# A quantized attention and LoRA kernel: the order of all five engines and the choice of PSUM banks computed by one list scheduler at build, instead of by fixed delays behind TensorE's order

### What does this kernel compute?

```python
x  = hidden_states                       # (2, 1024, 512)
xn = layernorm(x)
q, k, v = dequant_matmul(xn, qw_q/k/v, scales)   # 32 query heads, 8 key/value heads of 128
q, k = rope(q), rope(k)
attn = softmax(mask(q @ k.T / sqrt(128)))        # causal
ctx  = attn @ v
attention = dequant_matmul(ctx, qw_o, scales_o)
logits  = xn @ W_router.T                # 8 experts, 2 kept
ffn  = xn @ W_base.T + b_base + 2 * lora(xn, combine(top2(softmax(logits))))
out  = x + attention + ffn
```

### What does the change do?

A function `plan` takes the nominal order of TensorE's steps and builds the order of all five queues at once. For each engine it keeps one queue per kind of item, in which items keep their order; `awaited` lists what an item needs, `wanted` by when it is wanted (the nominal time of the TensorE step that uses it, less a slack), and tables give durations and DMA landing times. Again and again the engine that can start something first starts, among its items that can start within 0.03 us of the first, the one that is wanted most. TensorE's steps may run ahead of the furthest behind of their kinds by 1.0 us of nominal time (`AHEAD`); links of a chain that has begun are free of that bound. A bank is chosen when a step is placed. A projection, output or value-row step is begun only when one bank more than it needs would be free (`SPARE`). The letter patterns are the same as before, under more names. `begins`, `behind`, `weights_due`, `ring_places` and `AFTER` are gone, and each engine's program walks through its list. No instruction's form changes.

```diff
-AFTER = {
-    "SP sums": 5.7,
...
-    "DVE squares": 2.6,
-}
...
+def seconds(step):
+
+    kind = step[0]
+    if kind == "scores":
+        return 3 * sum(max(0.109, 0.4435e-3 * n) for n in (min(step[3] + 1, MOVED) * P, (step[3] + 1 - MOVED) * P) if n > 0)
+    if kind == "values":
+        return 3 * max(0.109, 0.4435e-3 * (HALF - max(0, step[4] - 4 * step[3]) * P))
...
+TAKES = {"low": 0.62, "square": 0.63, "inverse": 0.12, "norm": 0.99, "add": 0.67, "linear": 0.67, "row": 0.61, "terms": 2.3,
...
+LANDS = {"sums_out": 2.6, "sums_in": 3.6, "out": 1.9, "in": 7.5, "load": 4.0, "x_row": 3.4, "store": 4.4, "parked_y": 8.0, "last_rows": 8.0,
...
+AHEAD, SPARE, CROWDED = 1.0, 1, 6.0
+SLACK = {"high": 2.0, "low": 1.2, "max": 3.5, "exp": 2.5, "far": 16.0, "inverse": 9.0, "norm": 1.2, "rescale": 0.8, "terms": 6.5,
+         "sum": 4.5, "split": 3.0, "read": -5.0, "value": -3.0, "context": 3.0, "context_low": 2.0, "moved": 3.0, "moved_low": 2.0, "weight": 12.0}
+
+
+def plan(steps):
...
+    def room(step):
+        n = 2 if step[0] == "scores" and step[3] >= 4 else 1
+        free = [bank_free(m) for m in range(BANKS)]
+        late = sorted(free)[n + SPARE - 1] if SPARE and step[0] in ("project", "output", "rows_v") else 0.0
+        now = clock["PE"]
+        best = min(range(BANKS - n + 1), key=lambda lo: (max(now, *free[lo:lo + n]), max(now, free[lo - 1]) if lo else 1e9, max(free[lo:lo + n])))
+        return max(max(free[best:best + n]), late), best, n
+
+    def best_of(e):
+        found = []
+        tops = [(c, of[heads_at[e][c]]) for c, of in queues[e].items() if heads_at[e][c] < len(of)]
+        if e == "PE" and tops:
+            far = min(at_us[s] for _, s in tops) + AHEAD
+        for c, op in tops:
+            if e == "PE" and at_us[op] > far and (chain(op) not in places or op[0] == "values"):
+                continue
+            t = ready(e, op)
+            if t is None:
+                continue
+            if e == "PE" and chain(op) not in places and op[0] != "values":
+                t = max(t, room(op)[0])
+                if t >= 1e9:
+                    continue
+            found.append((max(t, clock[e]), at_us[op] if e == "PE" else t if e == "SP" else wanted(op), c, op))
+        if not found:
+            return None
+        first = min(x[0] for x in found) + 0.03
+        return min((x for x in found if x[0] <= first), key=lambda x: x[1])
...
-    STEPS = tensor_order()
-    PLACES = ring_places(STEPS)
+    ORDER, PLACES, _ = plan(tensor_order())
+    STEPS = ORDER["PE"]
...
-            for n in range(len(STEPS) + 1):
-                for _, u, h, i in sums[n]:
-                    if i % 4 == 3:
-                        store_sums(u, h, i // 4)
...
+            for kind, *of in ORDER["SP"]:
+                if kind == "sums_out":
+                    store_sums(*of)
+                elif kind == "sums_in":
+                    load_sums(*of)
...
```

More of the change, by code:

```diff
@@ L51 @@
 MOVED = 4
-AFTER = {
-    "SP sums": 5.7,
-    "SP sums back": 1.4,
-    "SP squares out": 3.4,
-    "SP squares in": 7.5,
-    "POOL add": 2.3,
-    "POOL split": 3.0,
-    "POOL context": 2.9,
-    "POOL moved": (14.2, 15.2),
-    "POOL moved on": 2.5,
-    "ACT turn": 0.0,
-    "ACT exp": 1.5,
-    "ACT rows": -0.4,
-    "ACT rescale": 0.1,
-    "ACT moved": (14.5, 14.9),
-    "ACT moved on": -0.4,
-    "ACT context": 1.7,
-    "DVE turn": 0.1,
-    "DVE max": 0.1,
-    "DVE sums": 2.3,
-    "DVE norm": 0.1,
-    "DVE add": 0.4,
-    "DVE rope": 0.7,
-    "DVE rows": 1.0,
-    "DVE squares": 2.6,
-}
 END = "T O T V V T T O V O O O O O V O V N N V E N V V E N E E"
@@ L281, in chain @@
-def chain(step):
-    return step[:4] if step[0] in ("project", "output") else ("base", *step[1:]) if step[0] == "lora_b" else step
-def ring_places(steps):
-    begun, ended, over = {}, {}, {}
-    at = begins(steps)
-    for k, s in enumerate(steps):
-        if s[0] != "values":
-            begun.setdefault(chain(s), k)
-            over[chain(s)] = k
-            ended[chain(s)] = at[k] + length(s) + {"project": 2.8, "scores": 1.6, "rows_v": 1.4, "turn": 1.7}.get(s[0], 1.2)
-    held, free, places = [None] * BANKS, [0.0] * BANKS, {}
-    for s, k in begun.items():
-        n = 2 if s[0] == "scores" and s[3] >= 4 else 1
-        open_at = [x is not None and over[x] > k for x in held]
-        lo = min((lo for lo in range(BANKS - n + 1) if not any(open_at[lo:lo + n])),
-                 key=lambda lo: (max(max(free[lo:lo + n]), at[k]), sum(free[lo:lo + n])))
-        places[s] = (lo, n, [x for x in dict.fromkeys(held[lo:lo + n]) if x])
-        held[lo:lo + n] = [s] * n
-        free[lo:lo + n] = [ended[s]] * n
-    return places
@@ new lines, with chain, emptied @@
+STRETCHES = {"max": (0.075, 0.1335), "exp": (0.285, 0.107)}
+WAKES = {"PE": 0.235, "ACT": 0.18, "DVE": 0.15, "POOL": 0.12, "SP": 0.07}
+STALLED = 0.09
+def chain(step):
+    return step[:4] if step[0] in ("project", "output") else ("base", *step[1:]) if step[0] == "lora_b" else step
+def emptied(step):
+    kind = step[0]
+    if kind in TURNED:
+        return ("low", *step)
+    return {"scores": ("max", *step[1:]), "rows_v": ("value_low", *step[1:]), "project": ("terms", *step[1:4]),
+            "output": ("add", *step[1:4]), "lora_a": ("lora_read", *step[1:]), "base": ("linear", *step[1:]),
+            "finish": ("row", *step[1:])}[kind]
@@ L807, in _ @@
             load_scales()
-            raw_due = weights_due(STEPS, -6.0)
-            sums = behind(STEPS, AFTER["SP sums"], "scores")
-            divided, sums_there = behind(STEPS, AFTER["SP sums back"], "values"), behind(STEPS, 10.2, "scores")
-            squares_out, squares_in = behind(STEPS, AFTER["SP squares out"], "scores"), behind(STEPS, AFTER["SP squares in"], "scores")
-            finished, rows_due = behind(STEPS, 0.9, "finish"), behind(STEPS, 3.2, "finish")
-            rotated = behind(STEPS, 12.0, "project")
@@ L1431, in _ @@
             row_stats(PARKED, 3)
-            turned_now, scored = behind(STEPS, AFTER["DVE turn"], *TURNED), behind(STEPS, AFTER["DVE max"], "scores")
-            summed, finished = behind(STEPS, AFTER["DVE sums"], "scores"), behind(STEPS, AFTER["DVE norm"], "values")
-            others = behind(STEPS, AFTER["DVE add"], "output", "lora_a", "lora_b", "finish")
-            projected = behind(STEPS, AFTER["DVE rope"], "project")
-            value_rows_made, squares_due = behind(STEPS, AFTER["DVE rows"], "rows_v"), behind(STEPS, AFTER["DVE squares"], "scores")
-            for n in range(len(STEPS) + 1):
-                for s in turned_now[n]:
+            for kind, *of in ORDER["DVE"]:
+                if kind == "low":
+                    s = tuple(of)
                     low(*s)
```

593 lines of the change are left out of this document (407 added, 186 removed).

### Where does the old version spend its time?

How to read it: one execution, slowest core, us unless ns; L and a number is a source line. 1 busy time by engine, 2 the same in 40 slices (tenths; PEclk the granted TensorE clock), 3 DMA queues, 4 the chain that set the end, 5 groups by cost and what they waited for, 6 DMA issues and landing times.

```text
span 2023.5 us, 29277 instructions
## 1 busy us (share of the span) xinstructions
PE 1832.8 (91%) x9580; PEld 1494.8 (74%) x9580; DVE 1542.1 (76%) x3082; ACT 1305.1 (64%) x2775; POOL 1153.6 (57%) x1085
## 2 busy tenths in 40 slices
PE   9898999999999999999878699898999999999997
PEld 6786777877787777877657577786777777777775
DVE  6757887788878787688756577877887788868885
ACT  3136777677767777577645466665776677766764
POOL 1135666566666666466563355655667566666653
PEclk8999999999999999999989899998999999999999
DMA  6305445244543455344723634534354444435443
GB/s 214 105 1 141 115 131 139 86 131 110 136 125 105 101 140 136 89 125 114 215 73 113 179 100 126 136 89 115 105 132 107 126 115 131 127 92 131 114 145 111
DMA packets 284623, 244.18 MB, mean 121 GB/s; under 512 B 32660, under 2 KB 213944, under 8 KB 284472
## 3 DMA queue, kind: packets, MB, share of 16 engines
q1 hardware_dynamic: 281160, 236.54, 43.3%
q0 software_dynamic: 2112, 4.19, 0.7%
q10 hardware_dynamic: 1200, 1.59, 0.2%
HBM read 164.40 MB, written 77.86 MB: 120 GB/s over the span
## 4 chain that ended last, share of the span: by engine, by line
PE 50%; DVE 21%; ACT 8%; issue 7%; POOL 6%; DMA 6%; SPq 1%; DVEq 0%; POOLq 0%
PE ring L1664 16%; PE O_ps L1509 13%; PE ring L1509 7%; DVE rope L1344 7%; PE ring L1599 6%; PE ring L1600 5%; ACT ring L1092 3%; DVE rope L1339 3%; DMA moved<-squares 3%; PE ring L1675 3%; DVE Y L1407 3%; DVE PT_low L1236 2%; ACT probs L1077 2%; DVE probs L1360 2%; POOL rope L928 2%
## 5 line engine op out<-in xcount | busy, mean ns | idle before, releaser
L1092 ACT ACTIVATE ring<-ring,ratios 128x512 f32<-128x512 f32 x736 | 472.8, 668 | 147.3 <-PE ring L1600 144.5
L1077 ACT ACTIVATE probs<-probs,negmax 128x128 f32<-128x128 f32 (+7 forms) x512 | 394.0, 771 | 198.7 <-DVE negmax L1360 197.1
L1360 DVE CUSTOM_DVE_ANT_0 probs<-ring,mask_row 128x128 f32<-128x128 f32 (+7 forms) x512 | 376.3, 753 | 101.5 <-PE ring L1664 100.3
L921 POOL TENSOR_TENSOR moved_low<-moved,moved_high 128x512 fp32r<-128x512 f32 x256 | 325.1, 1289 | 155.6 <-ACT moved_high L1000 154.5
L928 POOL TENSOR_TENSOR rope<-rope 128x512 f32<-128x512 f32 x160 | 206.0, 1287 | 328.0 <-DVE rope L1344 327.5
L1236 DVE TENSOR_TENSOR PT_low<-ring,PT_high 128x512 fp32r<-128x512 f32 (+3 forms) x515 | 249.3, 488 | 167.2 <-ACT PT_high L1000 132.5
L1000 ACT ACTIVATE PT_high<-ring 128x512 fp32r<-128x512 f32 (+3 forms) x515 | 223.9, 441 | 171.2 <-PE ring L1675 159.1
L1664 PE MATMUL ring<-K_high,Q_high 128*128 128x512 f32 (+3 forms) x768 | 242.2, 370 | 55.7 <-DVE PT_low L1236 23.1
L1599 PE MATMUL ring<-xnT_high,W 128*128 128x512 f32 x640 | 280.0, 438 | 11.9 <-ACT ring L1092 9.8
L957 POOL TENSOR_TENSOR ctx_low<-ctx_f,ctx_high 128x512 fp32r<-128x512 f32 x128 | 165.4, 1292 | 192.7 <-ACT ctx_high L1000 191.0
L1675 PE MATMUL ring<-ident,probs 128*128 128x128 f32 x1280 | 225.9, 280 | 36.2 <-DVE PT_low L1236 29.0
(11 more groups left out here) (149 smaller groups left out, 3746.3 us busy)
## 6 DMA issues: line engine op xcount, KB each, us to landing
squares<-probs SPq DMA_DIRECT2D x256, 256.0 KB, 2.0
moved<-squares SPq DMA_DIRECT2D x256, 256.0 KB, 5.8
R_sb<-row_sums SPq DMA_DIRECT2D x128, 256.0 KB, 3.5
raw<-in_qw_q SPq DMA_DIRECT2D x64, 256.0 KB, 4.1
raw<-in_qw_o SPq DMA_DIRECT2D x64, 256.0 KB, 3.5
raw<-in_qw_k SPq DMA_DIRECT2D x16, 256.0 KB, 2.9
raw<-in_qw_v SPq DMA_DIRECT2D x16, 256.0 KB, 3.1
stage<-in_scales_v SPq DMA_DIRECT2D x16, 256.0 KB, 4.1
```

The costliest lines, as they stand in the source:

```text
L921: nc.gpsimd.tensor_tensor(out=low, in0=moved[:, :, j, :], in1=high.bitcast(f32), op=ALU.subtract).then_inc(moved_done, 1)
L1077: nc.scalar.activation(probs[:, at], probs[:, at], ACT.Exp, bias=negmax[:, i:i + 1], scale=-1.0, accum_out=sums[:, i:i + 1]).then_inc(exp_ ...
L1092: nc.scalar.activation(place(step), place(step), ACT.Copy, scale=ratio(step)).then_inc(rescaled, 1)
L1360: nc.vector.tensor_tensor_reduce(row, ps, hidden_keys, -1.0, -MASKED, ALU.add, ALU.min, negmax[:, i:i + 1]).then_inc(negmax_ready, 1)
```

### What were the times without the change?

| | |
|---|---|
| median of 3 runs | 2034.65 us (2032.78 to 2037.78) |
| the profiled execution's own time | 2025.33 us |
| its span in the profile | 2023.5 us |
| granted TensorE clock, mean | 0.972 of full speed |
| busy: TensorE, VectorE, ScalarE, GpSimd | 1832.8, 1542.1, 1305.1, 1153.6 us |
| matmuls | 9580 |

### Faster or slower?

Faster: a run takes 3.8% less time than it did.

The changed kernel takes 1954.63 us (median of 4 runs, 1946.11 to 1962.32), the kernel before on the same chip 2033.72 us (2024.43 to 2037.78, 4 runs): ratio 0.9616, 95% interval 0.9559 to 0.9674. The gain is 79 us where 65 were forecast (1970 us), and the time lies between the forecast's bounds of 1935 and 2045 us.

> The change itself on the same chip as the other three, as their base. All theories: 1955 us (1945 to 1965).

The account below looks back on a forecast made before the run. TensorE, 91% busy, was held back by order on the queues. Gains of 75 us less 10 paid net 65, taking the profiled 2025.3 us to 1960; with medians 9.3 us higher, forecast 1970 us, range 1935 to 2045.

Parts of the forecast that it names:

- Batch change: Stretch at 1000 to 1170 us: earlier first queries, next head's queries and output rows save 17 us; the clock 5 more.
- (a): First queries of unit 8: GpSimd sums and splits the first half earlier; 6.4 us, of which 5 taken.
- (b): Next head's queries at the batch change: the split follows the first sum with one weight between; 3 us.
- (c): Output rows 4 to 7: earlier stores on SP and a new VectorE order save 9 of 12.4 us.
- `rescale`: TensorE's waits between links of chained products: a transpose and a product with V now stand between; 15 us saved.
- Waits for `low`: TensorE's waits for VectorE's `low`: 12 us saved before products with V, 20 us in bank waits before transposes and scores.
- Rival A: Begun chains bridge almost any gap on TensorE; two thirds of the waits and start-up go, 103 us, 1932 us; chance 0.18.
- What is paid: Rope terms between the `low`s of late halves on VectorE delay last maxima: 0.2 us for each of 46 halves, 10 us.
- rival C: Slower: VectorE becomes the limit in a head's late half, where terms stand between maxima; 2055 us; chance 0.12.
- new waits for negmax or for moved tiles: Sign on TensorE that the forecast is wrong and rival C right; no size given.
- Rival B: Small waits only change place, as VectorE's 96 us in 120 stay; batch change and half of `rescale` remain; 2010 us; chance 0.10.
- A steady unit: Sign that the forecast is right: a steady unit of 120 us shortens to 116 or 117 us.

Follow-up runs that it names:

- the fastest kernel: The changed kernel with the two loads of a value weight landing 2.5 us later in the planner's model: 1929.08 us, and 1943.83 us on another chip.

### Why was the prediction right, and where it erred?

The mechanism held: TensorE was bound by order, not by work, and the gain came from waits that went while the work stayed the same. VectorE's busy time was to stay too; it fell by 16.4 us, and TensorE's by 17.0. That the net came out near is in good part luck: two terms were too small on opposite sides, waits for `low` by 46 us and what is paid by 48.

**Batch change**, 17 us and 5 for the clock: right in its sum. (a) gave 2.3 us instead of 5 (the wait of 11.36 us is 9.04), (b) 2.4 instead of 3 (8.13 to 5.76), a third wait for Q_low of 1.5 us, which I had not priced, is gone, and (c) gave 9.3 instead of 9. Q_low 21.0 to 14.8 and the finished row 12.8 to 3.1 are 15.9 us, with 14.8 and 3.1 where "about 13" and "under 5" were named; the clock round it is 0.94 instead of 0.87. Of TensorE's 141.3 busy us there 0.06, 8 us, are lost, against 16.6 before: the 5 us were low by 3, and the whole 16.6 us did not come back. The Trainium skill's rule (TensorE: Matmul & The Clock Gate, Part 1) is that activity releases the throttle. I had let it give back all 16.6 us if the stretch were filled throughout, and with a wait of 9.0 us for Q_low left in it, it is not. Units 7 to 10 gave more, 41.8 us, since the small waits went there too.

**`rescale`**, 15 us: 19.8 to 7.9 shown, and 27 waits fewer at 0.15 us hidden behind each, 16 us. The number is right, the step is not: I gave it to the transposes and products that TensorE puts between two links, but with TensorE's order of before the waits are already down to 11.9 us in 18. So 11.5 of the 16 us (7.9 shown, 24 waits fewer at 0.15) came with the orders of the other engines and the banks.

**Waits for `low`**, 12 + 20 = 32 us: 78 us shown (86.0 less 8.4). This is the term that was mis-sized, in both halves. Of the bank waits I took "a good third: 20 us" out of 52, because terms still stand before the `low` at 618 us. They do still stand there (616.19 in the changed kernel), and yet 46.9 us went, all but 0.6 of it already with the other engines' orders and their banks (5.8 left) and nothing of the kind with banks alone (34.3 + 13.6 = 47.9 left). So what was missed is that scores and transposes are given banks that are free by then in a plan of both together. Of the waits before products with V I took 12 out of 33.9; 30.7 went. Here TensorE's own moves do it (26.0 left without them; banks alone leave 12.6, amid new waits elsewhere), and the freedom of begun chains is a part (11.0 left without it). Rival A named two thirds of both; it was nine tenths, and A's reason, the begun chains, holds for the smaller half.

**What is paid**, 10 us: measured are 36.0 us more for moved tiles, 17.4 for banks behind terms before scores, 4.3 for `negmax`, together 58 us (52 if the 5.2 us before transposes that went with the terms are taken off). Also mis-sized, and for another reason than I gave. I charged later last maxima from the terms in the late half; on average they end 14.5 us after the first scores instead of 14.3, which is near the 0.2 us per half that I charged. The first maxima come 1.1 us sooner, just under the 1.2 us at which rival C was to turn, and C did not come; so that mark was no good one. What I left out is that once TensorE stops waiting for `low`, a product reaches its moved tile sooner than the tile is there: the spare time fell from a median of 3.6 to 1.5 us. The sign "new waits for negmax or for moved tiles" stood in the prediction for C; it came with A's gain. Rival B was half right as well: three quarters of the 78 us came back at another place. The trace of before had shown how much there was to spare; I did not read it.

**A steady unit** of 116 to 117 us out of 120: there is no unit of 120 us. Even units went from 110 to 103, odd ones stayed at 116 to 117. The average gain of 3 us is in line, the reading is not: a window of 120 us hid that units alternate.

Terms by what is now known: the waits shown fell by 49.4 us (185.0 to 135.6), 60 waits fewer at the prediction's 0.15 us hidden and 0.11 us of start-up are 16 us (I had taken 55 for the start-up), and the clock at the batch change gives 8. That is an estimate of 73 us, against 76.7 us between the profiles from the first scores on.

### What carries over to other kernels?

When five strict queues feed one another, plan all of them together with durations from a trace, let work that already holds its bank run ahead, and choose the banks from that same plan: such banks alone made this kernel 2.3% slower. Before pricing a plan, measure how much the longest side path (here the squares' trip through memory) has to spare, in every head and not in one, since new waits appear where nothing is left of it. Then run several neighbouring plans, above all with other landing times for transfers: 1 to 1.5 us in one of them was worth 40 to 48 us here. For the same reason an edit of the planner is a weak experiment on its own: it builds a new plan around the one line. A stall that is moved off one tile can reappear at the next, so judge an edit by the time and not by the stall that it removes.

### What was not expected of the hardware?

The start phase has two lengths. Windows of the same kernel (value loads counted later) in its two profiles, columns as above; first the execution of 1929.2 us, then that of 1943.37 us:

```profile
60.00:75.00 15.00, 10.92 (x57) 8.60 (x55) 13.93 (x36) 2.20 (x6) 7.72 (x8) 0.89 0.56 196
75.00:102.00 27.00, 25.58 (x165) 22.57 (x164) 16.09 (x59) 7.56 (x16) 1.92 (x3) 1.00 0.26 80
```

```profile
60.00:75.00 15.00, 9.64 (x51) 7.55 (x50) 13.86 (x37) 1.31 (x4) 6.89 (x8) 0.99 0.62 210
75.00:102.00 27.00, 27.00 (x120) 26.03 (x119) 10.55 (x41) 7.34 (x16) 2.67 (x4) 0.50 0.25 79
```

Before 75 us TensorE stands still for 4.1 of 15 us in the first and 5.4 in the second. In the first the granted clock fell there (0.89 on average) and was back at 1.00 by 75 us. In the second it fell only at the end of that stretch and was 0.50, the lower level of 1.2 GHz, through 27 us in which TensorE was busy without a gap (27.00 of 27.00) and did 120 matmuls instead of 165. The Trainium skill (TensorE: Matmul & The Clock Gate, Part 1) says that activity releases the throttle; this trace does not agree for those 27 us. The first unit starts at 146.3 us in the one and 159.3 in the other, 13 of the 14.2 us between the two spans (1927.4 and 1941.6). The changed kernel's profile has the long form, that of before the short one:

```profile
75.00:102.00 27.00, 27.00 (x118) 25.81 (x118) 10.44 (x45) 6.94 (x15) 1.86 (x3) 0.51 0.25 79
```

```profile
75.00:102.00 27.00, 25.77 (x173) 22.97 (x173) 16.15 (x57) 7.78 (x18) 2.88 (x4) 1.00 0.25 80
```

So the 7.1 us that the start lost is no work of the plan's: with the short form the changed kernel would be some 13 us faster than its profile (an estimate; its two faster executions had spans of 1944.3 and 1947.9 us at clocks of 0.979 and 0.981), and the fastest kernel beats it by 16.2 us at a like start (1957.8 and 1941.6). Six of the fourteen profiles here have the long form. Only the profiled executions show their start, so medians of four can differ by several us through it alone. What decides between the two forms was not found.
